# Two sorted halves in the top-k, one chain for both weight maxima, and layer norms by block

### What is the reference?

```python
x = x + tanh(g_xattn[0]) * masked_attention_16_heads(layernorm(x), ctx, Wq, Wkv, Wout)
# fake-quantised weights: scale = max|W| / 127; Wq = round(W / scale) * scale, plus a rank-16 LoRA
x = x + tanh(g_ffn[0])   * qat_ffn(layernorm(x), W_fc, W_proj, lora)        # 256 -> 1024 -> 256, gelu
x = x + tanh(g_xattn[1]) * attention_1_head(layernorm(x), ctx, Wq, Wkv)
# experts: a score per token and expert, 6 Sinkhorn rounds, then each expert takes its 64 best tokens
affinity = sinkhorn(gate_query @ layernorm(x).T / exp(log_temp))            # 16 x 256
gates, idx = top_k(affinity, 64)
h = gelu(layernorm(x)[idx] @ w1 + b1)                                       # 256 -> 1024
x = x + tanh(g_ffn[1])   * scatter_add(idx, gates * (h @ w2 + b2))
```

### Which lines change?

Both weight maxima go through one chain of small steps: both matrices' maxima are transposed together, and step sizes for both come out at once; the second matrix is loaded and searched earlier. Widening the inverse softmax sums moves from ScalarE to GpSimd for three of four pairs. Of the eight chunks of transposed probabilities VectorE copies six and ScalarE two, as before, but the two are now the fourth and the last. The layer norms before the FFN, before the second attention and before the experts are normalised, transposed or copied by block of 128 tokens. GpSimd quantises the second matrix before it splits any expert's weights, and waits for the normalised blocks before it begins. The top-k sorts the two halves of the tokens side by side as 128-column rows on 48 partitions, merges the two sorted lists into a cutoff for each expert, and counts places with matmuls against a triangle of ones.

```diff
 pj_int = wpj.bitcast(BF16).rearrange("p (f d t) -> p f d t", f=FT, t=2)[:, :, :, 0]
 SB = ((0, 1), (6, 7))
-COPY_ACT = (2, 5)
+COPY_ACT = (3, 7)
...
     ld(bias_row[0:1], lora_b_w[0:1, FF:], ld_lora_b)
+    ld(wpj, ffn_w[:, KT * FF:], ld_pj)
     ld(attn1, attn1_w, ld_attn1)
-    ld(wpj, ffn_w[:, KT * FF:], ld_pj)
     ld(b2[0:E], b2_in, ld_b2)
...
+def dve_block_stats(dve, L, n):
+    before = LN_BLOCKS * L + 3 * n
+    dve.bn_stats(st[:, n, :], xs[:, n, :]).then_inc(ln_stat, 1)
+    dve.wait_ge(ln_stat, before + 1)
+    dve.bn_aggr(mv[:, n, :], st[:, n, :]).then_inc(ln_stat, 1)
+    dve.wait_ge(ln_stat, before + 2)
+    dve.tensor_scalar(vpe[:, n:n + 1], mv[:, n, 1:2], EPS, None, ALU.add).then_inc(ln_stat, 1)
+def pool_block_rstd(pool, L, n):
+    pool.wait_ge(ln_stat, LN_BLOCKS * L + 3 * n + 3)
+    pool.tensor_tensor(rstd[:, n:n + 1], vpe[:, n:n + 1], mhalf[:, n:n + 1], ALU.pow).then_inc(rstd_ready, 1)
+def dve_block_normed(dve, L, n):
+    dve.wait_ge(rstd_ready, NT * L + n + 1)
+    dve.tensor_scalar(xn[:, n, :], xs[:, n, :], mv[:, n, 0:1], rstd[:, n:n + 1],
+                                     ALU.subtract, ALU.mult).then_inc(xn_ready[L], 1)
...
-        pe.wait_ge(ready, n + 1)
-        for k in range(KT):
-            last = pe.transpose(bank(to)[:, k * S + n * P:k * S + n * P + P], tokens[:, n, k * P:k * P + P], ident[:, :])
+def pe_block_transposed(pe, ready, tokens, L, n, to):
+    pe.wait_ge(ready, n + 1)
...
-def act_xT(act, L, src):
-    act.wait_ge(xT_mm[L], 1)
-    act.activation(xT.rearrange("p k s -> p (k s)"), bank(src), ACT.Copy).then_inc(xT_ready[L], 1)
+def act_block_xT(act, L, n, src):
+    act.wait_ge(xT_mm[L], n + 1)
...
+def pe_maxima_as_rows(pe, rows):
+    pe.wait_ge(absmax, 2)
+    pe.transpose(rows, wmx[:, 0:2], ident[:, :]).then_inc(absmax_rows, 1)
...
+    dve.tensor_reduce(wtop[0:2, 0:1], rows, AX.X, ALU.max).then_inc(row_max, 1)
+    dve.wait_ge(row_max, 1)
+    dve.tensor_scalar(wtop[0:2, 1:3], ident[0:2, 0:2], wtop[0:2, 0:1], None, ALU.mult).then_inc(row_max, 1)
...
+    pe.wait_ge(row_max, 2)
+    pe.matmul(cols, ones[0:2, 0:P], wtop[0:2, 1:3], start=True, stop=True).then_inc(max_spread, 1)
...
+    def inverse_widened(p):
...
+        pool.wait_ge(rsum_ready, p + 1)
...
+        pool.tensor_copy(wide[:, p % 2, :].rearrange("p (h a) -> p h a", a=A),
+                         rsum[:, n, HM * m:HM * m + HM].unsqueeze(2).broadcast_to([P, HM, A])).then_inc(wide_ready, 1)
...
+    pool.wait_ge(b_fc_ready, 2)
+    inverse_widened(0)
...
+    inverse_widened(1)
...
+    inverse_widened(2)
     pool.wait_ge(step_size, 2)
     pool.tensor_scalar(wfc, wfc, wsc[:, 1, 0:1], ROUND, ALU.mult, ALU.add).then_inc(fc_scaled, 1)
     pool.wait_ge(fc_scaled, 1)
     pool.tensor_scalar(fc_int, wfc.rearrange("p (k f) -> p k f", k=KT), -ROUND, 1.0, ALU.add, ALU.mult).then_inc(fc_ready, 1)
+    for n in range(NT):
+        pool_block_rstd(pool, 1, n)
+    pool.wait_ge(xn_ready[1], NT)
 @block.tensor
...
-            pe.wait_ge(step_size, 1)
         if p >= 2:
             pe.wait_ge(att_ready, p - 1)
         probs_copied(pe, 2 * p)
...
+        if n == 0:
+            pe.wait_ge(step_size, 1)
         for m in range(KT):
...
-            pe_maxima_as_row(pe, 0, ROW)
         if c == 4:
-            pe_maximum_spread(pe, 0, bank(5)[:, 3 * P - 1:3 * P])
             weighted(1)
             inverse_spread(1)
+            pe_maxima_as_rows(pe, bank(1)[0:2, 0:P])
+        if c == 5:
+            pe.wait_ge(ones_set, 1)
+            pe_maxima_spread(pe, bank(1)[:, P:P + 2])
         if c == 6:
             pe.wait_ge(ld_attn1, 16)
             inverse_spread(2)
             weighted(2)
             projected(0)
...
+        if c == 3:
+            normalised(0)
             dve.wait_ge(ld_pj, 16)
             greatest(dve, 1, wpj)
-        if c == 3:
-            dve_row_maximum(dve, 0, ROW)
-            normalised(0)
-        if c == 4:
-            dve_steps(dve, 0, bank(5)[:, 3 * P - 1:3 * P])
+        if c == 5:
+            dve_row_maxima(dve, bank(1)[0:2, 0:P])
+        if c == 6:
+            dve_steps(dve, bank(1)[:, P:P + 2])
+        if c == 7:
+            dve.wait_ge(gates_ready, 2)
+            added(0)
+            dve.wait_ge(x_attn0, 1)
+            dve_block_stats(dve, 1, 0)
         if c == 5:
             normalised(1)
-        if c == 6:
-            dve.wait_ge(gates_ready, 2)
-            added(0)
-            dve_first_stats(dve, 1, x_attn0)
     normalised(2)
-    dve_row_maximum(dve, 1, bank(7)[0:1, 0:P])
+    dve.wait_ge(att_ready, 3)
+    dve_block_normed(dve, 1, 0)
     normalised(3)
-    dve_steps(dve, 1, bank(7)[:, P:P + 1])
     added(1)
     dve.wait_ge(x_attn0, NT)
...
-        if c % 2 == 1 and c + 1 < CHUNKS:
-            inverse_widened(c // 2)
         if c % 2 == 0 and c >= 2:
             inverse_copied(c // 2 - 1)
+        if c == CHUNKS - 1:
+            inverse_widened(NPAIR - 1)
...
-    inverse_widened(3)
-    inverse_copied(3)
+    inverse_copied(NPAIR - 1)
...
 def _(dve):
-    dve_stats(dve, 1, 1)
-    dve_normed(dve, 1)
-    for k in range(KT):
-        dve.wait_ge(xT_hi, k + 1)
-        dve.tensor_tensor(xT_parts[:, 1, k, :], bank(1 - k, S), xT_parts[:, 0, k, :], ALU.subtract).then_inc(xT_lo, 1)
+    dve_block_stats(dve, 1, 1)
+    dve_block_normed(dve, 1, 1)
+    for n in range(NT):
+        dve.wait_ge(xT_hi, n + 1)
+        dve.tensor_tensor(xT_parts[:, 1, :, n * P:n * P + P], bank(n, S).rearrange("p (k t) -> p k t", k=KT),
+                          xT_parts[:, 0, :, n * P:n * P + P], ALU.subtract).then_inc(xT_lo, 1)
...
-SPLIT = (0, 3, 5, 8, KT * E)
+SPLIT = (0, 0, 8, 9, KT * E)
 @block.gpsimd
 def _(pool):
     for half in range(SPLIT[0], SPLIT[1]):
         pool_lower(pool, half)
-    pool_rstd(pool, 1)
-    pool.wait_ge(step_size, 5)
     pool.tensor_scalar(wpj, wpj, wsc[:, 1, 1:2], ROUND, ALU.mult, ALU.add).then_inc(pj_scaled, 1)
     pool.wait_ge(pj_scaled, 1)
     pool.tensor_scalar(pj_int, wpj.rearrange("p (f d) -> p f d", f=FT), -ROUND, 1.0, ALU.add, ALU.mult).then_inc(pj_ready, 1)
...
-        for k in range(KT):
-            last = pe.transpose(bank(1 - k)[:, n * P:n * P + P], xn[:, n, k * P:k * P + P], ident[:, :])
-            if n == NT - 1:
-                last.then_inc(xT_mm[1], 1)
+        pe_block_transposed(pe, xn_ready[1], xn, 1, n, n)
     pe.wait_ge(fc_ready, 1)
...
-    pe_transposed(pe, x_ffn0, xs, 2, 1)
-    keep_busy(pe, 5, 9)
+    for n in range(NT):
+        pe_block_transposed(pe, x_ffn0, xs, 2, n, 1 - n)
+    keep_busy(pe, 5, 4)
...
-WARMUP2 = 30
+WARMUP2 = 16
...
-    aff = bank(2)[0:E, 0:S]
-    src = aff
-    for _ in range(CAP // 8):
-        step(dve.max(m8[0:E, :], src))
-        step(dve.match_replace(out=wk[0:E, :], in_to_replace=m8[0:E, :], in_values=src, imm_value=-1.0))
-        src = wk[0:E, :]
-    chosen = bank(5)[0:E, 0:S]
-    step(dve.tensor_scalar(chosen, wk[0:E, :], 0.0, None, ALU.is_lt))
-    step(dve.tensor_tensor_scan(posn[0:E, :], ones[0:E, :], chosen, 0.0, ALU.mult, ALU.add))
-    step(dve.tensor_tensor(posn[0:E, :], posn[0:E, :], chosen, ALU.mult), "places")
+    src = bank(2)[0:TE, 0:P]
+    for i in range(CAP // 8):
+        step(dve.max(best[0:TE, 8 * i:8 * i + 8], src), "lists")
+        if i < CAP // 8 - 1:
+            step(dve.match_replace(out=wk[0:TE, 0:P], in_to_replace=best[0:TE, 8 * i:8 * i + 8], in_values=src, imm_value=-1.0))
+            src = wk[0:TE, 0:P]
+    merged = bank(6)[0:E, CAP:2 * CAP]
+    dve.wait_ge(second_list, 1)
+    step(dve.tensor_tensor(merged, bank(6)[0:E, 0:CAP], best[0:E, :], ALU.max))
+    step(dve.tensor_reduce(cutoff[0:E, :], merged, AX.X, ALU.min), "cutoff")
     dve.wait_ge(route_pe, 3)
-    pos = bank(3)[:, 0:NT * E].rearrange("p (n e) -> p n e", n=NT)
+    cut_all = bank(3)[:, 0:E].unsqueeze(1).broadcast_to([P, NT, E])
+    dve.tensor_tensor(beyond[:, :, 0, :], cut_all, affB[:, :, :], ALU.is_lt).then_inc(beyond_ready, 1)
+    dve.tensor_tensor(beyond[:, :, 1, :], cut_all, affB[:, :, :], ALU.is_equal).then_inc(beyond_ready, 1)
+    dve.wait_ge(route_pe, 4)
+    counts = bank(3)[:, 2 * E:2 * E + 2 * NT * E].rearrange("p (n i e) -> p n i e", n=NT, i=2)
+    both = bank(3)[:, 8 * E:8 * E + 2 * NT * E].rearrange("p (n i e) -> p n i e", n=NT, i=2)
+    pos = bank(3)[:, 16 * E:16 * E + NT * E].rearrange("p (n e) -> p n e", n=NT)
+    step(dve.tensor_tensor(both, counts, beyond[:, :, :, :], ALU.mult))
+    step(dve.tensor_reduce(pos, both.rearrange("p n i e -> p n e i"), AX.X, ALU.add), "places")
...
     step(dve.tensor_reduce(vsum[:, :], bank(1)[:, 0:NT * E].rearrange("p (n e) -> p e n", n=NT), AX.X, ALU.add), "sums_read")
     step(dve.reciprocal(rd, vsum[:, :]))
-    dve.wait_ge(inverse_sums, 1)
-    dve.tensor_scalar(b2[0:E, :], b2[0:E, :], rm[0:E, 0:1], None, ALU.mult).then_inc(affm_ready, 1)
...
+    step(dve.scalar_tensor_tensor(out=affT[:, :, :], in0=pos, scalar=CAP + 0.5, in1=affT[:, :, :], op0=ALU.is_lt,
```

(120 more changed lines are left out.)

70 lines of the change are left out of this document (27 added, 43 removed).

### What does the profiler show before the change?

One profiled execution on the slowest core, in us unless ns is written; L12 is line 12 of the kernel. 1 busy time (PEld: TensorE's weight loads), 2 busy tenths in 40 slices (PEclk: granted clock), 3 DMA queues, 4 the chain that ended last, 5 costly groups with the idle time before them and its releaser, 6 DMA issues.

```text
span 163.8 us, 4211 instructions; the slowest of 8 cores (155.2 to 163.8 us)
## 1 busy us (share of the span) xinstructions
PE 140.1 (86%) x1719; PEld 100.6 (61%) x1719; DVE 66.2 (40%) x225; ACT 71.7 (44%) x264; POOL 82.7 (51%) x70
## 2 busy tenths in 40 slices
PE   6699686893489989889998798199999999999991
PEld 2364355672258678777633697178777868778650
DVE  1818959667526453632499893001010101101013
ACT  3139965552157353172000279302927547274420
POOL 3724806989920009709999963799402950000000
PEclk9999877899779999999579999758999999999998
DMA  5999999999999999999500069971999998000001
GB/s 124 237 287 352 326 340 342 332 348 344 344 342 346 338 348 336 350 352 320 214 4 0 0 180 290 270 292 24 362 302 326 290 382 370 10 4 4 0 0 64
DMA packets 6276, 38.90 MB, mean 237 GB/s; under 512 B 721, under 2 KB 994, under 8 KB 1906
## 3 DMA queue, kind: packets, MB, share of 16 engines
q1 hardware_dynamic: 6258, 38.64, 70.8%
HBM read 38.38 MB, written 0.26 MB: 236 GB/s over the span
## 4 chain that ended last, share of the span: by engine, by line
PE 63%; DVE 18%; ACT 6%; issue 5%; DMA 4%; SPq 0%; POOL 0%; DVEq 0%; ACTq 0%
PE ps L1173 20%; PE ps L1157 14%; DMA ring<-attn_w 4%; PE ps L343 3%; ACT ring L612 3%; DVE xn_xT L290 3%; PE ps L740 3%; DVE region L991 2%; PE ps L1182 2%; PE ps L1135 2%; DVE m L990 2%; PE ps L404 2%; DVE ring L529 2%; PE ps L765 2%; DVE wmx L308 1%
## 5 line engine op out<-in xcount | busy, mean ns | idle before, releaser
L714 POOL TENSOR_TENSOR ring<-ring 128x1024 bf16<-128x1024 f32 x32 | 59.7, 1902 | 14.2 <-DMA ring<-experts 14.2
L1173 PE MATMUL ps<-ring,region 128*64 128x256 f32 x256 | 32.5, 409 | 3.8 <-issue 3.8
L1273 ACT ACTIVATE region<-ps,rest_sb 128x64 f32<-128x64 f32 x128 | 27.1, 369 | 6.5 <-PE ps L1157 6.5
L1173 PEld LDWEIGHTS ps<-ring,region 128*64 128x64 f32 x256 | 20.5, 147 | 14.0 <-issue 5.3
L1245 DVE SCALAR_TENSOR_TENSOR region<-ps,gsl,region 128x256 bf16<-128x256 f32 x8 | 3.9, 484 | 56.2 <-ACT region L1281 53.2
L1157 PEld LDWEIGHTS ps<-region,ring 128*128 128x128 bf16 x768 | 23.2, 98 | 2.6 <-issue 1.9
L1157 PE MATMUL ps<-region,ring 128*128 128x64 bf16 x768 | 24.3, 193 | 0.0
L343 PE MATMUL ps<-identb 128*128 128x128 bf16 x164 | 14.9, 232 | 0.0
L1281 ACT ACTIVATE region<-ps,gsl 128x256 bf16<-128x256 f32 x8 | 3.8, 474 | 24.1 <-PE ps L1173 24.1
L612 ACT ACTIVATE ring<-ring,nmax 128x120 f32<-128x120 f32 x32 | 12.2, 384 | 2.9 <-PE ps L413 1.6
L343 PEld LDWEIGHTS ps<-identb 128*128 128x128 bf16 x164 | 11.4, 105 | 2.2 <-issue 1.4
(11 more groups left out here) (215 smaller groups left out, 206.1 us busy)
## 6 DMA issues: line engine op xcount, KB each, us to landing
ring<-experts SPq DMA_DIRECT2D x32, 1024.0 KB, 21.3
ring<-ffn_w SPq DMA_DIRECT2D x2, 512.0 KB, 8.1
region<-attn_w SPq DMA_DIRECT2D x1, 1024.0 KB, 9.6
ring<-ffn_w SPq DMA_DIRECT2D x1, 1024.0 KB, 12.6
ring<-attn_w SPq DMA_DIRECT2D x2, 376.0 KB, 6.1
rest_sb<-rest SPq DMA_DIRECT2D x1, 294.5 KB, 9.3
xs<-x SPq DMA_DIRECT2D x1, 256.0 KB, 3.0
ring<-attn_w SPq DMA_DIRECT2D x1, 256.0 KB, 6.7
```

Of the source, the lines that this page charges most:

```text
L714: pool.tensor_tensor(w1b[s][:, k, :, 0], w1[s][:, k, :], w1b[s][:, k, :, 1], ALU.subtract).then_inc(w1_ready, 1)
L1173: last = pe.matmul(bank(4 + r % 2)[CAP * i:CAP * i + CAP, 0:D], h[e % 4][:, j, :], w2[e % SLOTS][:, j, :], start=(j == 0), stop=(j == EF - ...
L1273: last = act.activation(h[e % 4][:, j, :], bank(e % 4)[:, j * CAP:j * CAP + CAP], ACT.Gelu_apprx_tanh, bias=b1T[:, e, j:j + 1])
```

### What were the times without the change?

| what | value |
|---|---|
| time, median of 3 runs (lowest to highest) | 164.92 us (163.93 to 165.61) |
| the profiled execution: its own time / span of its slowest core | 165.53 us / 163.8 us |
| spans of the 8 cores | 155.2 to 163.8 us |
| busy share of the span: TensorE / VectorE / ScalarE / GpSimd | 86% / 40% / 44% / 51% |
| chain that ended last, by engine | TensorE 63%, VectorE 18%, ScalarE 6%, issue 5%, DMA 4% |
| DMA | 38.90 MB, mean 237 GB/s |

### What did the forecast say?

Ahead of the experts the chain of waits was taken to set the time, the experts being TensorE-bound; -4.0 - 2.4 - 0.5 + 1.0 = -5.9 took 164.9 to 159.0 us, range 155.8 to 161.8.

### What happened to the run time?

The kernel now needs 3.0% less time.

| kernel | time, median (lowest to highest) | ratio to before, 95% interval |
|---|---|---|
| before | 165.24 us (163.93 to 165.61, 4 runs) | |
| after | 159.85 us (159.63 to 160.60, 4 runs) | 0.970 (0.963 to 0.976) |

The kernel is faster by 3.0%, 5.4 us; 159.0 us had been forecast. In some executions two or more cores are granted a lower clock (about 0.81 in the worst) and take longer; the ratios in this document leave those out, while the median of a run's own executions may contain some. The profiled execution of the kernel after took 159.63 us, its slowest core 157.9 us. VectorE's share of the span fell from 40% to 38%, TensorE's rose from 86% to 89%. The last two rows are TensorE's busy share and its granted clock, in tenths, in 40 equal slices of the span.

The account below looks back on a forecast made before the run.

Parts of the forecast that it names:

- The norm: Ahead of the FFN: GpSimd waits for both blocks, one is normalised earlier, one instruction stays on the chain; about -4.0 us.
- The top-k: Eight rounds folded to 128 columns, 7.7 to about 5.0 us; cutoff, spread and counting matmuls +0.3 us; together -2.4 us.
- Norms by block: In the two later norms, transposes and copies by block hide about half of a copy each: -0.5 us.
- The first attention: Second weight maximum two chunks earlier, where later scores wait for VectorE; less ScalarE work gives some back: net +1.0 us.
- the late step sizes: Single chain of maxima: GpSimd's first quantisation starts later but should still end before the norm; no separate size.
- the way to a slower kernel: Late step sizes push quantisation and GpSimd's square roots 5 us beyond the norm's start; with other costs about 166.3 us; slower 0.03.
- The experts: Their stretch is TensorE-bound and unchanged; it begins earlier by what the front saves.
- The four terms of the forecast: Norm ahead of the FFN -4.0, top-k -2.4, two later norms by block -0.5, weight maxima net +1.0 us.

### Why the prediction came true, and where it was off

**The main cause.** The kernel gained 5.4 us (165.2 to 159.9) mostly because GpSimd no longer quantises the second weight matrix while VectorE normalises the tokens for the FFN. With that wait alone added to the kernel before, the time was 160.9 us, a ratio of 0.972 (0.957 to 0.987) where the whole change has 0.970 (0.963 to 0.976). The rest of the change shows no gain on top: it won about 2 us in the top-k and lost about 2 us ahead of the FFN. The two normalising instructions had taken 2.07 and 2.63 us, beside two GpSimd instructions of 1.99 and 2.46 us that started within 0.1 us of them, and took 0.41 us each without them. Each ended 0.1 to 0.2 us after the GpSimd instruction beside it (39.9 against 39.8 us, 42.5 against 42.3), on all eight cores: their length was that of GpSimd's instruction and not of their own work. The Trainium skill has this in "SBUF — State Buffer", section "Who interferes with whom": VectorE in a two-port mode and GpSimd take a shared port pair for a whole instruction, and the second to issue is blocked until the first is through. The lengths and ends agree. Two details stay open: in the second pair the recorded starts lie 0.02 us apart with VectorE's first, and VectorE needed only 0.14 us behind GpSimd's end for work that takes 0.41 by itself.

**The norm, forecast at -4.0 us.** Measured -4.3 us from the end of the first attention to the first FFN matmul (8.0 to 3.7), medians of eight cores. The mechanism was right, and so was the size in this stretch. The 0.57 us by which the forecast priced an undisturbed instruction was the middle of 0.41 and 0.73; the longer of the two ran beside a GpSimd instruction of 0.69 us, and without a neighbour it is 0.41. But the -4.3 us flatter the change, since one block's normalising and its wait for GpSimd now lie in the attention's stretch. Both stretches together fell by 1.1 us (33.4 to 32.3), where -4.0 and +1.0 had been forecast; with the wait alone they fell to 30.2. What was not named is a second gain that goes with it: TensorE had stood almost idle for 4.6 us, and on the slowest core the FFN then had a granted clock of 0.66 between 44 and 48 us. With the wait alone the slowest core had 1.00 from 38 to 50 us, and FFN and second attention took 21.7 us instead of 22.9. The Trainium skill's "TensorE: Matmul & The Clock Gate", section "What's actually happening", says that the throttled state is the default and activity releases it; the fall after the idle stretch agrees.

**The top-k, forecast at -2.4 us.** Measured -2.0 us. The lists came out near the forecast: 7.7 us became 5.2, with 5.0 forecast. But the forecast's source, another VectorE operation that falls from 0.48 to 0.28 us between 256 and 128 columns, gives 4.5 us by its ratio, and 4.2 without the last replacement, so the 5.0 does not follow from it. The instructions themselves fell less, from 0.42 to 0.29 us. What turns the lists into places rose from 2.1 us to 2.5 on six cores and to 2.8 on two, where +0.3 had been allowed. With the top-k alone changed the stretch fell from 9.7 to 7.7 us, and the kernel had a ratio of 0.988 (0.973 to 1.003).

**Norms by block, forecast at -0.5 us.** Measured -0.3 us from the first FFN matmul to the end of the second attention (22.9 to 22.6), and nothing in the stretch after it. The change had brought back the very clash that it took away. GpSimd now splits eight halves of expert weights in one go, 1.9 us each, and on three of eight cores it is still at it when VectorE scales two variances: 0.17 us of work took 1.94. With three halves moved behind this norm that instruction took 0.17 us on every core and the stretch 20.8 us, but the next one rose from 14.6 to 16.8, since the third norm now met GpSimd (1.63 us for its two variances). On the five other cores of the kernel after, the FFN itself took 16.9 us instead of about 15.3, with a granted clock of 0.57 between 48 and 52 us on one of them; why the clock fell there wasn't found.

**The first attention, forecast at +1.0 us.** This is the step that failed: measured +3.3 us (25.4 to 28.7). The forecast had priced one thing, the second weight maximum moved into the middle of the loop, had given back more than half of it for less work on ScalarE, and had called the late step sizes harmless: GpSimd's first quantisation should end before the norm. The price was too small, and this last step was wrong. Two chains of waits run to the last product of this attention, and both had grown. Medians of eight cores, in us from the start of the query matmuls:

| | before | after | after, TensorE's steps of the maxima one chunk later | the same, second search cut short |
|---|---|---|---|---|
| GpSimd begins to quantise the first matrix | 16.0 | 22.1 | 20.6 | 18.4 |
| GpSimd's quantisation ends | 20.6 | 26.6 | 25.2 | 22.9 |
| TensorE's last weighted sum ends | 24.0 | 26.6 | 26.3 | 21.6 |
| VectorE's last product begins | 24.1 | 27.6 | 26.3 | 23.9 |

The first chain is GpSimd's. The step sizes came 6 us later, since they now need both maxima and stand two chunks further on; GpSimd's root for the first block comes behind its quantisation, and VectorE's queue has that block ahead of the last product. The weighted sum was ready and the product waited for 0.6 to 1.8 us, 1.2 in the median and 0.6 on the slowest core. The forecast had named this as the way to a slower kernel, at 5 us.

The second chain is VectorE's and TensorE's, 2.6 us longer at the last weighted sum. Moving TensorE's two steps of the chain of maxima one chunk later brought the sum 0.3 us earlier, and the step sizes 1.5 us earlier, so that the product waited no longer (0.06 us on seven cores): the loop fell to 27.4 us. Cutting the second search from 2.28 us to a sixteenth of the columns as well brought the sum 4.7 us earlier, far more than the 2.0 us of work left out, but the loop only to 25.4, because the product then waited 2.3 us for GpSimd on every core. So the search at this place costs more than its own length, and the two causes hide each other: the loop takes the later of the two chains. Part of it is clock: after a stretch in which TensorE was busy for 1.85 of 5 us it had 0.50 for the next 5 us, and four matmuls of 256 columns took 2.08 us instead of 1.13; with the search cut short the same stretch had 1.00 on the three cores read. What less work on ScalarE gave back was not measured by itself.

**The experts, forecast as unchanged.** They took 54.6 us instead of 55.8 in the median, and on the slowest core a pause of TensorE of 3.8 us in which it waited for nothing that the profile shows shrank to 0.2 us, with a new one of 1.5 us a little later. The traces show what the pauses go with: the loading of the program itself. In all eight traces, each such pause of more than 0.7 us between the top-k and 150 us stands before the same few instructions of TensorE, number 1723, 1979, 2491 or 2747 as the trace counts its matmuls and weight loads (one less where a record is missing), which lie 256 or 512 apart, and each ends 1.0 to 1.6 us after a packet of 16 KB of the queue of instructions has landed; in the pause of 3.8 us that packet ran from 102.71 to 104.13 us and TensorE went on at 105.67. No run moved these loads on purpose, so that they cause the pauses is read from this coincidence, and why some come late is open.

The pauses are why the total came out close, and that is luck. The four terms of the forecast, -5.9 us in sum, measured -3.3 (-4.3, -2.0, -0.3, +3.3). The last addition came 4.4 us earlier in the median core (157.1 to 152.7 us), but 5.9 us earlier on the slowest, which sets the time and had had the longest pause. That made up for most of the 2.3 us that the attention loop cost more than forecast.

**The placement of ScalarE's copies.** With the two copies put back to the third and sixth chunk the loop was 28.9 us, the same within 0.5, so they are not what it lost its time to. That kernel took 161.96 us, ratio 0.983 (0.972 to 0.995), of which 0.7 us are seen on the way to the first FFN matmul; the rest is open.

### What carries over to other kernels?

Where a VectorE instruction lasts several times as long as the same instruction elsewhere, look at what GpSimd runs at that moment and how long that takes, before its own work is made shorter: one wait in GpSimd's queue was worth about as much as the whole rewrite. Then follow GpSimd's queue to the next place where VectorE is on the chain, since work that is only moved meets it there. And price a search or a reduction in a software-pipelined loop (one whose engines work on different chunks at a time) at its full length, plus what TensorE's lower clock costs behind the hole that it leaves: 2.0 us of search left out brought the last weighted sum 4.7 us earlier. Where two chains end close together, write down the end of both, since a run that shortens one shows no more than the distance to the other. And a total near its forecast does not show that the terms were: here a pause on the slowest core hid that they were 2.6 us off.

### What did the runs show of the hardware?

- Even a VectorE instruction of two elements per partition can last as long as a GpSimd instruction of 1.9 us beside it: 1.94 us instead of 0.17 for a 128x2 tensor_scalar in SBUF, with the GpSimd instruction ending at 58.64 and VectorE's at 58.67.
- bn_stats (0.43 us), which ran beside the same GpSimd work, did not get longer, and neither did MAX8 (0.29 us beside GpSimd's splitting).
- MAX8 took 0.42 us over 256 columns on 16 partitions and 0.29 over 128 columns on 48; MATCH_REPLACE8 0.40 and 0.27. Twice the columns cost 1.5 times as much, although the wider one used a third of the partitions.
- TensorE's pauses of 0.7 to 3.8 us in the experts stood before its instruction 1723, 1979, 2491 or 2747 in all eight traces and ended 1.0 to 1.6 us after a 16 KB packet of the instruction queue.
